# Feed-forward of a hyperbolic attention block: two linear layers against one product with matrices made on chip

**Profile.** One profiled execution on the slowest core, in us unless ns is written; L12 is line 12 of the kernel. 1 busy time (PEld: TensorE's weight loads), 2 busy tenths in 40 slices (PEclk: granted clock), 3 DMA queues, 4 the chain that ended last, 5 costly groups with the idle time before them and its releaser, 6 DMA issues.

```text
span 2483.3 us, 96145 instructions
## 1 busy us (share of the span) xinstructions
PE 2358.1 (95%) x39648; PEld 1570.9 (63%) x39648; DVE 1570.9 (63%) x7207; ACT 1350.9 (54%) x4515; POOL 569.8 (23%) x1177
## 2 busy tenths in 40 slices
PE   8899999999999999999868999999999999999999
PEld 6677777777777777776333665646556465564666
DVE  5777777777777877777466546546465464655330
ACT  4555555555555555555748556565555665556432
POOL 0222222332223222232222203222031221212100
PEclk9999999999999999999979999999999999999999
DMA  4111111110000000000103002030020301102020
GB/s 114 33 36 42 32 40 42 32 30 25 30 27 29 27 27 30 26 23 15 65 0 115 1 14 110 0 124 1 33 92 1 124 1 52 72 1 98 1 81 9
DMA packets 51880, 102.74 MB, mean 41 GB/s; under 512 B 10468, under 2 KB 33380, under 8 KB 47348
## 3 DMA queue, kind: packets, MB, share of 16 engines
q1 hardware_dynamic: 48036, 94.06, 11.2%
q10 hardware_dynamic: 3408, 2.52, 0.3%
HBM read 75.53 MB, written 21.04 MB: 39 GB/s over the span
## 4 chain that ended last, share of the span: by engine, by line
PE 42%; DVE 4%; ACT 3%; issue 2%; POOL 1%; DVEq 0%; ACTq 0%
PE bank L1262 13%; PE bank L1276 12%; PE bank L1470 4%; PE bank L1478 4%; ACT pexp L2032 2%; PE bank L1383 2%; PE bank L1368 1%; PE bank L1435 1%; PE bank L1297 1%; POOL hs L2111 1%; PE bank L1353 1%; PE bank L1314 1%; DVE x L1595 0%; DVE x L1598 0%; DVE spl L1786 0%
## 5 line engine op out<-in xcount | busy, mean ns | idle before, releaser
L135 PE MATMUL psFI<-wh,Hs 128*8 128x128 f32 (+3 forms) x8192 | 324.8, 276 | 60.5 <-DVE Hs L250 47.1
L135 PE MATMUL psOR<-wh,RH 128*16 128x128 f32 (+3 forms) x8320 | 321.4, 272 | 2.5 <-ACT RH L338 2.1
L135 PEld LDWEIGHTS psFI<-wh,Hs 128*8 128x8 f32 (+3 forms) x8192 | 182.2, 99 | 178.9 <-DVE Hs L250 178.4
L2032 ACT ACTIVATE pexp<-bank 128x1024 f32<-128x1024 f32 x256 | 244.2, 1022 | 33.8 <-PE bank L1368 33.6
L338 ACT ACTIVATE RH<-RT 128x16 f32<-128x16 f32 x512 | 111.0, 217 | 261.3 <-DVE RT L254 261.3
L1262 PE MATMUL bank<-x3T,ew 128*128 128x512 f32 x512 | 239.2, 594 | 0.0
L329 ACT ACTIVATE sFI<-FIT 128x32 f32<-128x32 f32 x512 | 118.6, 232 | 200.3 <-DVE FIT L234 195.5
L234 DVE STREAM_TRANSPOSE FIT<-psFI 128x128 f32<-128x128 f32 x512 | 162.3, 317 | 101.0 <-PE psFI L135 98.5
L135 PEld LDWEIGHTS psOR<-wh,RH 128*16 128x16 f32 (+1 forms) x8320 | 205.6, 104 | 5.1 <-ACT RH L338 3.7
L135 PE MATMUL psG<-wh,Hs 128*8 128x64 f32 (+3 forms) x8192 | 208.3, 219 | 0.0
L1276 PE MATMUL bank<-ew,hidden 128*128 128x256 f32 x864 | 201.0, 379 | 0.0
(11 more groups left out here) (358 smaller groups left out, 4631.3 us busy)
## 6 DMA issues: line engine op xcount, KB each, us to landing
ew<-in_ew SPq DMA_DIRECT2D x32, 1024.0 KB, 9.6
qkv_scratch<-qkvr SPq DMA_DIRECT2D x31, 384.0 KB, 2.7
big<-qkv_scratch SPq DMA_DIRECT2D x7, 1536.0 KB, 7.6
XX<-in_xT SPq DMA_DIRECT2D x31, 256.0 KB, 2.7
x_scratch<-xr SPq DMA_DIRECT2D x32, 128.5 KB, 2.4
x<-x_scratch SPq DMA_DIRECT2D x8, 514.0 KB, 8.8
ada<-ada_scratch SPq DMA_DIRECT2D x8, 512.0 KB, 8.4
out_x<-x SPq DMA_DIRECT2D x7, 512.0 KB, 3.3
```

What stands on the lines that cost most here:

```text
L135: last = pe.matmul(bank[32 * j:32 * j + width, :], state(k), weights[:, k, j, cols], start=False, stop=k == KC - 1, tile_position=(0, 32 * ...
L2032: up(act.activation(M.pexp[:, n % 2, 2 * pr:2 * pr + 2, :], M.PS[pr][:, :, :], ACT.Exp, scale=1.0 / math.sqrt(HD)), "exps")
```

**Starting point.**

| what | value |
|---|---|
| median of 3 runs | 2486.86 us |
| span of the profiled execution | 2483.3 us |
| TensorE (PE) busy in the span | 2358.1 us (95%) |
| VectorE (DVE) busy | 1570.9 us (63%) |
| ScalarE (ACT) busy | 1350.9 us (54%) |
| GpSimd (POOL) busy | 569.8 us (23%) |
| PE busy from 1667 to 1821 us, one round | 151.67 of 154 us |
| DVE, ACT, POOL busy in that round | 86.19, 91.68, 32.72 us |
| granted TensorE clock in that round | 1.00 |

**Task.**

```python
def plin(x, w, b):
    return expmap0(logmap0(x) @ w + b)
...
xm = expmap0(xn * (1 + sc_mlp) + sh_mlp)
ff = plin(plin(xm, w_f1, b_f1), w_f2, b_f2)     # w_f1 256 x 1024, w_f2 1024 x 256
ff_t = g_mlp * logmap0(ff)
return mobius_add(residual, expmap0(ff_t))
```

**Modification.** wf2 and the transpose of wf1 are loaded side by side as one array `wf`. In round 0 the kernel makes `gram` = wf1 [wf2 | wf1^T] (256 x 512) and the rows b_f1 [wf2 | wf1^T] and |b_f1|^2 once. In each round four 128-token tiles of z are multiplied by `gram`; the left half, with the bias row, is the output, and the right half gives |u|^2 = z . (z wf1 wf1^T) + 2 z . (wf1 b_f1) + |b_f1|^2. The work on the next batch's heads, which stood between the eight blocks, is put in other places in the order of ScalarE and VectorE.

```diff
 TensorE
-        for m in range(FC):
-            if m >= 2:
-                pe.wait_ge(*at("u", b, m - 1))
-            for k in range(KC):
-                last = pe.matmul(bank(m % 2), W["wf1"][:, k, m * P:(m + 1) * P], M.zT[:, k, :], ...)
-            last.then_inc(M.sem("u_ps"), 1)
-            if m:
-                second(m - 1)
+        for q in range(NQ):
+            for k in range(KC):
+                last = pe.matmul(bank(q), M.zT[:, k, q * P:(q + 1) * P], M.gram[:, k, :], start=k == 0, stop=k == KC - 1)
+            last.then_inc(M.sem("ff_ps"), 1)
         if experts:
             up(FC + LEAD + 3)
-        second(FC - 1).then_inc(M.sem("ff_ps"), 1)
-        if experts:
             down(FC + 3)
-        pe.wait_ge(*at("u_ss", b))
-        for q in range(NQ):
-            last = pe.matmul(bank(0)[:, q:q + 1], M.uss[:, q * P:(q + 1) * P], M.ones[:, 0:1], ...)
...
         output_transposes(0)
         back(H // 4 - 1)
+        if not experts:
+            gram(0)
...
         if not experts:
-            pe.wait_ge(*at("ratio2", b))
-            kept_busy(2)
+            gram(1)
+            gram_of_bias()
+            pe.wait_ge(*at("gram", b))
 VectorE
+        def linear_outputs(q):
+            dve.wait_ge(*at("ff_ps", b, q + 1))
+            dve.wait_ge(C.sem, C.n)
+            C.link(dve.tensor_tensor_reduce(out=M.dump_dve[:, :], in0=z[:, q, :], in1=bank(q)[:, D:], scale=1.0, scalar=S[:, 9, q:q + 1],
+                                            op0=ALU.mult, op1=ALU.add, accum_out=acc[:, 7, q:q + 1]))
+            up(dve.tensor_tensor(M.w[:, q, :], bank(q)[:, 0:D], M.ff_rows[:, 0:D], ALU.add), "ff_bias")
         if heads:
             head_sums(b + 1, 0)
             head_sums(b + 1, 1)
-        for m in range(1, FC):
-            dve.wait_ge(*at("u_sq", b, m + 1))
...
+        linear_outputs(0)
+        linear_outputs(1)
+        if heads:
+            head_sums(b + 1, 2)
+            head_sums(b + 1, 3)
+            head_totals(b + 1)
+        linear_outputs(2)
+        linear_outputs(3)
+        dve.wait_ge(C.sem, C.n)
+        up(dve.tensor_scalar(acc[:, 7, :], acc[:, 7, :], 0.0, None, ALU.max), "ss_f")
+        if heads:
+            head_factors(b + 1)
         dve.wait_ge(*at("pow_f", b))
...
+        mobius_products(lambda q: M.w[:, q, :], W["bf2"], M.ada25[:, 3, :], M.x1, 1)
+        if heads:
+            for q in range(NQ):
+                scaled(b + 1, q)
         mobius_factors(M.norm2.X2, 1)
+        if heads:
+            for q in range(NQ):
+                low_parts(b + 1, q)
         mobius_sum(1)
 ScalarE
-        for m in range(FC):
-            act.wait_ge(*at("u_ps", b, m + 1))
-            up(act.activation(M.uT[:, m, :], bank(m % 2), ACT.Identity, bias=W["bf1"][:, m:m + 1]), "u")
-            act.wait_ge(*at("u", b, m + 1))
-            up(act.activation(M.usq[:, m, :], M.uT[:, m, :], ACT.Square), "u_sq")
...
         if b + 1 < NB:
-            high_parts(b + 1, NQ - 1)
+            for q in range(NQ):
+                heads_squared(b + 1, q)
+            head_roots(b + 1)
+            act.activation(M.exp_scratch[:, :], M.mhalf[:, 0:1], ACT.Gelu_apprx_tanh)
         hidden(14)
         mobius_squares(1, lambda: hidden(15))
+        if b + 1 < NB:
+            for q in range(NQ):
+                high_parts(b + 1, q)
         hidden(16)
         tanh(1)
         hidden(17)
```

More of the change, by code:

```diff
@@ L420, in __init__ @@
         self.of = {}
-        for name, shape in (("wo", [P, KC, D]), ("wf1", [P, KC, FF]), ("wf2", [P, FC, D]),
+        for name, shape in (("wo", [P, KC, D]), ("wf", [P, FC, 2 * D]),
                             ("sw1", [P, KC, FF]), ("sw2", [P, FC, D]), ("gate_w", [P, 3 * KC, E]),
@@ L1163 @@
         "splT_ps": 8, "scores": 32, "av": 16, "O_ps": 4, "tT_ps": KC, "wo_ps": 1,
-        "zsT_ps": KC, "u_ps": FC, "ff_ps": 1, "utot_ps": 1, "x3T_ps": KC, "logits": 1, "b6_ps": 1, "eup": STEPS, "edown": STEPS,
+        "zsT_ps": KC, "gram_ps": 4, "ff_ps": NQ, "x3T_ps": KC, "logits": 1, "b6_ps": 1, "eup": STEPS, "edown": STEPS,
         "log2": 1, "squares2": 1, "a_sq": 2, "w_sq": 2, "qkv_sq": NQ, "h_sqrt": 1,
-        "hi": 2 * NQ, "splT_A": 3, "exps": 32, "tT_lo": 1, "tanh": 2, "xp": 2 * NQ, "zsT_lo": 1, "u": FC, "u_sq": FC, "x3T_lo": 1,
+        "hi": 2 * NQ, "splT_A": 3, "exps": 32, "tT_lo": 1, "tanh": 2, "xp": 2 * NQ, "zsT_lo": 1, "gram": 5, "x3T_lo": 1,
         "l_exp": 1, "hidden": STEPS, "y_act": 2 * NQ,
@@ L1171 @@
         "head_f": 1, "qk": 2 * NQ, "lo": 2 * NQ, "splT_B": 5, "oT": 4, "O": 4,
-        "o_t": 4, "tT_hi": 1, "a": 2 * NQ, "w": 2 * NQ, "n2": 2, "pq": 2, "zs": NQ, "zsT_hi": 1, "u_ss": FC - 1, "x_out": NQ, "x3T_hi": 1,
+        "o_t": 4, "tT_hi": 1, "a": 2 * NQ, "w": 2 * NQ, "n2": 2, "pq": 2, "zs": NQ, "zsT_hi": 1, "ff_bias": NQ, "x_out": NQ, "x3T_hi": 1,
         "x3_moved": 1, "gate_in": 1, "l_max": 1, "idx": 1, "g6": 1, "b6": 1, "x3_bias": NQ, "x3_out": NQ,
-        "pow2": 3, "pow_h": 1, "root_o": 4, "pow_o": 1, "pow_f": 1, "pow_m": 2, "vt": NQ, "y": 2 * NQ,
+        "pow2": 3, "pow_h": 1, "root_o": 4, "pow_o": 1, "pow_f": 1, "pow_m": 2, "vt": NQ, "y": 2 * NQ, "wide": 1,
     }
@@ L1207, in place @@
         self.pexp = sb("pexp", [P, 2, 4, 512])
-        self.uT = self.pexp[:, :, :, :].rearrange("p a b c -> p (a b) c")
+        self.gram, self.ff_rows, self.bias_square = sb("gram", [P, KC, 2 * D]), sb("ff_rows", [P, 2 * D]), sb("bias_square", [P, 1])
+        self.bias_wide = self.hidden[:, 0:2, :].rearrange("p a (m w) -> p (a m) w", w=P)
         halves = [self.spl[:, a].rearrange("p q h s d -> p (q h s d)").bitcast(fp32) for a in range(2)]
@@ L1211, in place @@
         self.hsq = self.spl[:, :, :, :, :, :].rearrange("p a q h s d -> p (a q h s d)").bitcast(fp32)
-        self.dump, self.dump_dve, self.uss = sb("dump", [P, 8, D]), sb("dump_dve", [P, D]), sb("uss", [P, T])[:, :]
-        self.usq = self.splT[:, :, :, :].rearrange("p a h t -> p (a h t)").bitcast(fp32).rearrange("p (m t) -> p m t", m=FC)
+        self.dump, self.dump_dve = self.pexp[:, 0, :, :].rearrange("p j (h d) -> p (j h) d", d=D), sb("dump_dve", [P, D])
         self.norm2 = Norm(self.S, sb("mv2", [P, NQ, 2]), sb("st62", [P, NQ, 6]), self.acc[:, 0, :])
@@ L1320, in kept_busy, with gram, gram_of_bias @@
         for _ in range(n):
-            pe.matmul(bank(4), W["wf1"][:, 0, 0:P], W["wf1"][:, 1, 0:T], start=True, stop=True)
+            pe.matmul(bank(4), W["wf"][:, 0, 0:P], W["wf"][:, 1, :], start=True, stop=True)
+    def gram(k):
+        for m in range(FC):
+            last = pe.matmul(bank(4 + k), W["wf"][:, m, D + k * P:D + (k + 1) * P], W["wf"][:, m, :], start=m == 0, stop=m == FC - 1)
+        last.then_inc(M.sem("gram_ps"), 1)
+    def gram_of_bias():
+        pe.wait_ge(*at("wide", b))
+        for m in range(FC):
+            last = pe.matmul(bank(6), M.bias_wide[:, m, :], W["wf"][:, m, :], start=m == 0, stop=m == FC - 1)
+        last.then_inc(M.sem("gram_ps"), 1)
+        for m in range(FC):
+            last = pe.matmul(bank(7)[:, 0:1], M.bias_wide[:, m, :], W["bf1"][:, m:m + 1], start=m == 0, stop=m == FC - 1)
+        last.then_inc(M.sem("gram_ps"), 1)
     def output_transposes(k):
@@ L1342, in split_transposes @@
             v16 = bank(hp2).bitcast(fp16)
-            if a == 0 and hp2 in (0, 2):
-                pe.wait_ge(*at("a" if hp2 else "ss_f", batch - 1))
+            if a == 0:
+                pe.wait_ge(*at("ff_bias", batch - 1, hp2 + 1))
             for q in range(NQ):
@@ L1465, in tensor_round @@
         pe.wait_ge(*at("zsT_hi", b))
-        def second(m):
-            pe.wait_ge(*at("u", b, m + 1))
-            for q in range(NQ):
-                last = pe.matmul(bank(2 + q // 2)[:, (q % 2) * D:(q % 2 + 1) * D], M.uT[:, m, q * P:(q + 1) * P], W["wf2"][:, m, :],
-                                 start=(m == 0 and q % 2 == 0), stop=m == FC - 1, skip_group_check=True)
-            return last
-        for m in range(FC):
-            if m >= 2:
-                pe.wait_ge(*at("u", b, m - 1))
+        for q in range(NQ):
             for k in range(KC):
-                last = pe.matmul(bank(m % 2), W["wf1"][:, k, m * P:(m + 1) * P], M.zT[:, k, :], start=k == 0, stop=k == KC - 1)
-            last.then_inc(M.sem("u_ps"), 1)
-            if m:
-                second(m - 1)
+                last = pe.matmul(bank(q), M.zT[:, k, q * P:(q + 1) * P], M.gram[:, k, :], start=k == 0, stop=k == KC - 1)
+            last.then_inc(M.sem("ff_ps"), 1)
         if experts:
             up(FC + LEAD + 3)
-        second(FC - 1).then_inc(M.sem("ff_ps"), 1)
-        if experts:
             down(FC + 3)
-        pe.wait_ge(*at("u_ss", b))
-        for q in range(NQ):
-            last = pe.matmul(bank(0)[:, q:q + 1], M.uss[:, q * P:(q + 1) * P], M.ones[:, 0:1], start=q == 0, stop=True, skip_group_check=True)
-        last.then_inc(M.sem("utot_ps"), 1)
         if experts:
@@ L1664, in norm_ratio, with mobius_products @@
         C.link(clipped_ratio(N.s1, N.n_, N.t0, C))
```

(73 more changed lines are left out.)

**After the run.** The edit saved 4.3% of the run time.

The changed kernel takes 2380.18 us (median of four runs, 2378.07 to 2381.64) against 2487.0 us (four runs): ratio 0.9568, 95% interval 0.9556 to 0.9580. The forecast was 2393 us, between 2362 and 2427.

A forecast was written before the change was run, and what follows sets the result against it. The prediction took TensorE to set the pace in rounds with experts. From 2486.9 us it took 75 for rounds 1 to 6 and 21 for round 7, and added 2 for round 0: 2393 us, between 2362 and 2427.

The forecast's parts named there:

- TensorE sets the pace, and it loses about 21.4 us of work per round: Rounds with experts: TensorE works 151.7 of 154 us; the gram product takes 6.9 us instead of 28.3, 21.4 less.
- two waits for ScalarE's gelus: Rounds 1 to 6: up 17 waits about 4.5 us for hidden 15, up 18 about 4.5 more for hidden 16.
- Round 7 gains nearly all of it, 21 us: Last round: it prepares no heads, so nearly all of TensorE's saved work shortens it, 21 us.
- Round 0 loses 0 to 3 us: Round 0: gram is made in TensorE's idle time, the head chain eats the shorter product; 0 to 3 us lost.
- What would have made it slower: Rounds 1 to 6: in-order ScalarE and VectorE hold TensorE over 25 us each, giving 2495 us; chance of slower 0.04.

**Why the prediction came out right, and where its sizes were off.**

The forecast was 2393 us and the time is 2380.18; it put the gain at 94 us where the two profiled executions differ by 107.0.

**TensorE sets the pace, and it loses about 21.4 us of work per round.** Shown. The feed-forward went from about 27.5 us of matmuls and 0.8 us for the norm to one product of 6.9 us. With matmuls of the same length (21.4 us in each round) put back behind the new product, and all else as changed, the kernel took 2481.48 us against 2487.21 before: the gain is TensorE's work, and what ScalarE was freed of brought nothing by itself. In columns the old pair streams 16 x 512 + 32 x 256 = 16,384 per round and the new product 8 x 512 = 4,096, a quarter; a quarter of 27.5 is 6.9. The Trainium skill, in "FP8 and Floating Point Precision", section "TensorE Precision Notes", says that a true FP32 matmul makes four passes through the array. An estimate from that, four times 512 columns at 2.4 GHz, is 853 ns a matmul; the trace agrees: 6.86 us for eight matmuls of 512 columns is 858 ns each.

**In rounds 1 to 6 two waits for ScalarE's gelus, about 4.5 us each, give back 9 us.** The mechanism was right in both places; the size was a little off. The two waits cost 2.6 and 4.0 us in round 3, and 1.8 us went to a slower clock, which the forecast did not have. In each of the six rounds the two waits together held TensorE up by 6.6 us; the clock took another 1.8 in four of them and next to nothing in rounds 2 and 6. Over the six rounds the loss is 21.4 - 13.8 = 7.6 us a round instead of 8.9, so the gain is 82.6 us instead of 75. The first wait was thought longer because the four vt products were taken at 4 x 0.92 us from an average before, and the root of the head norms at 2.67; here they took 2.36 and 2.30 us. That GpSimd's root behind vt and ScalarE's gelu behind the high parts cause the waits is shown: with the root moved ahead of vt the kernel took 2369.74 us, with the gelu moved ahead of the high parts 2363.21, with both 2347.61.

**Round 7 gains nearly all of it, 21 us.** It gained 21.5: it prepares no heads, and only a wait of 0.4 us was left.

**Round 0 loses 0 to 3 us.** This step missed: round 0 became 2.7 us shorter. The preparation of the next batch's heads did eat the shorter product, and TensorE stood idle for 22.7 us ahead of the transposes (the granted clock was 0.50 from 1290 to 1308 us), as forecast. But the scores of round 1 start at 1319.73 us instead of 1321.90. The traces show what moved: before, ScalarE's last two copies of the transposes stood behind its four steps that make z (1318.16), which waited for VectorE, and ended at 1321.68; after, z is made at 1306.83, and these copies have ended by 1316.40. That this is the cause was not tried by a run of its own.

**What would have made it slower,** waits of over 25 us in each of six rounds, did not come: the two waits together held TensorE up by 6.6 us a round.

So the main cause of the measured time: 21.4 us less TensorE work in each of seven rounds, 150 us, of which 46 us (7.6 in each of six) went back: about 40 to two waits for ScalarE's gelus and about 6 to the slower clock behind them. Changing the order on GpSimd and on ScalarE brought 30 of the 46 back (5.0 in each of six). Round 0 adds 2.7.

**What to carry to other kernels.**

Two linear layers with nothing elementwise between them can be one product with a matrix made once, and a norm between them a quadratic form; count the streamed columns to see what it saves. But where the long product was the cover under which other engines prepared something, its removal uncovers their program order: look for the results on the path (here a 1 us root, and a gelu) that stand behind work needed only later, and put those first. Removing one such wait can hand its time to the next, so judge the two together: apart they gave 10.4 and 17.0 us, together 32.6.

**What the runs showed of the hardware.**

A short wait can cost more than itself. In the kernel before, TensorE had the full granted clock in the steady rounds (1.00). After the change it had 0.95 in the first 31 us from the product's start in round 3, behind waits of 2.40 and 3.80 us, and 0.89 in round 4, behind waits of 2.40 and 2.10 us. A step that takes 1.88 us took up to 3.28 in round 4, and 3.45 and 3.54 in round 3 of the two kernels with one of the two orders changed, near twice as much: the level of 1.2 GHz instead of 2.4. The clock does not fall each time: with the gelu alone moved ahead, the step behind the wait of 2.40 us took 2.71 to 3.54 us in four rounds and 1.98 in the other two. In the kernel with both orders changed, waits of 0.45 and 1.56 us left the clock at 1.00.

What the slow steps cost depends on what comes next. Rounds 2 and 6 were 1.7 us shorter than the others after the change: in both, the low clock fell on up 17, whose delay the next wait then took up. With the gelu alone moved ahead, all six rounds were 137.2 to 137.3 us long, with the low clock or without.

VectorE slows down beside GpSimd. The four products that make the block's output took 1.67 us alone after the change, and 2.65 us beside the vt products where the root had been moved ahead of these. The Trainium skill, in "SBUF — State Buffer", section "Who interferes with whom", says that a VectorE instruction with two inputs in SBUF contends with a GpSimd instruction that reads SBUF; the trace agrees, as these read w and the bias from SBUF while GpSimd reads `big`. The same shows where TensorE had no wait for it: the four sums that make x (L1725) took 3.54 us beside GpSimd's additions in round 3 after the change, and 1.67 us before, when the two did not meet.
